# Two groups of the second layer started inside the last blocks of the first, and bias-row steps spread over blocks 10 to 22

## The edit

Three things are changed. On TensorE and ScalarE, `down(0)`, `expert(0)` and `down(1)` with their activations go to the ends of blocks 35, 36 and 37, in bank 7 in place of banks 0 and 1. The remaining turns and `post` products are placed again in the steps after the loop. On VectorE, `split3` becomes `split_step`, one operation per block: the in_group cast goes to block 10, the domain biases' parts to blocks 11 to 15, the row of response biases to 16 and its parts to 17 to 21, two small constants to 22. On the sync queue the transfers of these rows are issued at windows 27, 31 and 34.

```diff
+        DOWN = [bk[7]] * 2 + [bk[0]] * (NQ - 2)
+        EXPERT = [bk[7]] + [bk[1]] * (NQ - 1)
...
 sync, in the loop over windows
+                if w == 27:
+                    sp.wait_ge(s["rsp_done"], 2)
+                    ld(sp, bp_dram, bparts[:, :, :], "bpd_done")
+                if w == 31:
+                    sp.wait_ge(s["bpd_done"], 16)
+                    sp.wait_ge(s["pad_zero"], 2)
+                    ld(sp, brow3[0:3 * H, :, :], ..., "brow3_done")
+                if w == 34:
+                    sp.wait_ge(s["rsp_done"], 3)
+                    for j in range(3):
+                        ld(sp, rb3[j:j + 1, :], rsp[0:1, j, :], "rb3_done")
...
 scalar, in the loop
+                if w == W - 3:
+                    hidden(0)
+                if w == W - 2:
+                    keep(0)
+                if w == W - 1:
+                    hidden(1)
...
 vector
+            def split_step(k, n, full, rest, parts):
+                if n:
+                    dve.wait_ge(s["rsp_step"], 4 * k + n)
+                if n == 0:
+                    dve.tensor_copy(parts[:, 0, :], full).then_inc(s["rsp_step"], 1)
+                elif n == 1:
+                    dve.tensor_tensor(rest[:, 0, :], full, parts[:, 0, :], ALU.subtract).then_inc(s["rsp_step"], 1)
+                elif n == 2:
+                    dve.tensor_copy(parts[:, 1, :], rest[:, 0, :]).then_inc(s["rsp_step"], 1)
+                elif n == 3:
+                    dve.tensor_tensor(rest[:, 1, :], rest[:, 0, :], parts[:, 1, :], ALU.subtract).then_inc(s["rsp_step"], 1)
+                else:
+                    dve.tensor_copy(parts[:, 2, :], rest[:, 1, :]).then_inc(s["rsp_done"], 1)
...
+                if w == 10:
                     dve.wait_ge(s["pad_zero"], 2)
                     dve.tensor_copy(in_group...).then_inc(s["in_group_done"], 1)
-                if w == POST + 1:
+                if 11 <= w <= 15:
                     dve.wait_ge(s["bias_done"], 1)
-                    split3(1, brow[:, :], brest, bparts)
-                if w == POST + 2:
+                    split_step(1, w - 11, brow[:, :], brest, bparts)
+                if w == 16:
                     dve.tensor_tensor(rrow[:, 2, :], rrow[:, 0, :], rrow[:, 1, :], ALU.add).then_inc(s["rrow_a"], 1)
+                if 17 <= w <= 21:
                     dve.wait_ge(s["rrow_a"], 1)
-                    split3(2, rrow[:, 2, :], rrow[:, 3:5, :], rsp)
-                if w == POST + 3:
+                    split_step(2, w - 17, rrow[:, 2, :], rrow[:, 3:5, :], rsp)
+                if w == 22:
                     dve.tensor_scalar(hb2[:, :], gb2, 0.5, None, ALU.mult).then_inc(s["hb2_done"], 1)
...
 tensor, in the loop and after it (post(1) now waits for hid_done 2 where it waited for xT_done NB)
+                if w == W - 3:
+                    down(0)
+                if w == W - 2:
+                    expert(0)
+                if w == W - 1:
+                    down(1)
+
+            residual(0)
+            turn(W - 3)
+            for t in range(NQ):
+                up(t)
+                if t < 2:
+                    turn(W - 2 + t)
+                if t + 1 < NQ:
                     expert(t + 1)
                 if t + 2 < NQ:
                     down(t + 2)
-                if t < 1:
-                    turn(W - 1 + t)
-                if t == -2:
-                    residual(0)
-                if -1 <= t <= 3:
-                    post(t + 2)
+                if t <= 2:
+                    post(t + 1)
+                if t == 3:
+                    post(5)
...
+                if t == 2:
+                    post(4)
```

More of the change, by code:

```diff
@@ L163, in cond_seq_program @@
             shift_done nmr2_done y2_done y2T_done x2T_done pool_done x2k_a x2k_done z_done3 h1_mm h1_done st_mm
-            tanh_done st_done o_done rrow_a rsp_a rsp_b rsp_c rsp_d rsp_done out_done
+            tanh_done st_done o_done rrow_a rsp_step rsp_done out_done
             pad_zero rb3_done hb2_done saf_a saf_done""".split()
@@ L229, in _ @@
                     ld(sp, dw_dram, dG[:, :], "dwd_done")
+                if w == 27:
[4 more added lines that the diff above has]
+                    sp.wait_ge(s["pad_zero"], 2)
+                    ld(sp, brow3[0:3 * H, :, :], bp_dram.rearrange("(i h) k n -> (h k) i n", h=H), "brow3_done")
+                if w == 34:
+                    sp.wait_ge(s["rsp_done"], 3)
+                    for j in range(3):
+                        ld(sp, rb3[j:j + 1, :], rsp[0:1, j, :], "rb3_done")
                 if w == 13:
@@ L234, in _ @@
                     ld(sp, dW[A * h:A * h + A, :, :], dw_dram.rearrange("(h n) (a o) -> h a n o", h=H, a=A)[h], "dW_done")
[L236 to L243, removed]
             sp.wait_ge(s["out_done"], 16 * NQ)
@@ L407, in to_order, with gate_h1, gate_tanh, keep @@
                    .then_inc(s["x1T_done"], 1)
+            def gate_h1(k):
+                act.wait_ge(s["h1_mm"], k + 1)
+                after(act, "st_mm", k - 1)
+                act.activation(h1[:, k % 2, :, :],
+                               GATE[k][:, 0:QB].rearrange("p (b o) -> p b o", o=1).broadcast_to([NP, QB, SO]), ACT.Relu,
+                               bias=gb1, scale=1.0 / S).then_inc(s["h1_done"], 1)
+            def gate_tanh(k):
+                act.wait_ge(s["st_mm"], k + 1)
+                after(act, "st_done", k)
+                act.activation(stg[:, :], STRENGTH[k][:, 64:65], ACT.Tanh, bias=hb2[:, :], scale=0.5)\
+                   .then_inc(s["tanh_done"], 1)
+            def keep(i):
+                act.wait_ge(s["eo_mm"], i + 1)
+                after(act, "up_done", i - 1)
+                act.activation(eo[:, i % 2, :], EXPERT[i][:, 0:H * S], ACT.Copy).then_inc(s["eo_done"], 1)
+            def hidden(i):
+                act.wait_ge(s["down_done"], i + 1)
+                after(act, "eo_mm", i - 1)
+                act.activation(hid[:, i % 2, :], DOWN[i][:, 0:H * S], ACT.Gelu, bias=db4s[:, :]).then_inc(s["hid_done"], 1)
+            def normalize(k):
+                p, r = k % 2, k % NL
+                act.wait_ge(s["nmr2_done"], k + 1)
+                after(act, "y2T_done", k - 1)
+                after(act, "x2k_a", k - 1)
+                for g in range(G):
+                    last = act.activation(y2[:, p, g * D:(g + 1) * D], UP[p][:, g * D:(g + 1) * D], ACT.Identity,
+                                          scale=ln2s[:, r, 1, g:g + 1], bias=ln2s[:, r, 3, g:g + 1])
+                last.then_inc(s["y2_done"], 1)
+            def x2_T(k):
+                act.wait_ge(s["y2T_done"], k + 1)
+                act.activation(x2T[:, k, :], bk[3][:, :], ACT.Identity, scale=lnc[:, 0:1], bias=lnc[:, 1:2])\
+                   .then_inc(s["x2T_done"], 1)
             for w in range(W + 1):
@@ L430, in _ @@
             act.wait_ge(s["hb2_done"], 1)
-            def gate_h1(k):
-                act.wait_ge(s["h1_mm"], k + 1)
-                after(act, "st_mm", k - 1)
-                act.activation(h1[:, k % 2, :, :],
-                               GATE[k][:, 0:QB].rearrange("p (b o) -> p b o", o=1).broadcast_to([NP, QB, SO]), ACT.Relu,
-                               bias=gb1, scale=1.0 / S).then_inc(s["h1_done"], 1)
-            def gate_tanh(k):
-                act.wait_ge(s["st_mm"], k + 1)
-                after(act, "st_done", k)
-                act.activation(stg[:, :], STRENGTH[k][:, 64:65], ACT.Tanh, bias=hb2[:, :], scale=0.5)\
-                   .then_inc(s["tanh_done"], 1)
[L445 to L454, removed]
-            def normalize(k):
-                p, r = k % 2, k % NL
-                act.wait_ge(s["nmr2_done"], k + 1)
-                after(act, "y2T_done", k - 1)
-                after(act, "x2k_a", k - 1)
-                for g in range(G):
-                    last = act.activation(y2[:, p, g * D:(g + 1) * D], UP[p][:, g * D:(g + 1) * D], ACT.Identity,
-                                          scale=ln2s[:, r, 1, g:g + 1], bias=ln2s[:, r, 3, g:g + 1])
-                last.then_inc(s["y2_done"], 1)
-            def x2_T(k):
-                act.wait_ge(s["y2T_done"], k + 1)
-                act.activation(x2T[:, k, :], bk[3][:, :], ACT.Identity, scale=lnc[:, 0:1], bias=lnc[:, 1:2])\
-                   .then_inc(s["x2T_done"], 1)
-            for t in range(-2, NQ):
+            to_order(W - 3)
+            for t in range(NQ):
                 if t >= 1:
                     normalize(t - 1)
-                if 0 <= t + 1 < NQ:
+                if t < 2:
+                    to_order(W - 2 + t)
+                if t + 1 < NQ:
                     keep(t + 1)
@@ L480, in _ @@
                     hidden(t + 2)
-                if t < 1:
-                    to_order(W - 1 + t)
-                if -1 <= t <= 3:
-                    copies(t + 2)
+                if t <= 2:
+                    copies(t + 1)
+                if t == 3:
+                    copies(5)
                 if t >= 4:
@@ L490, in _ @@
```

(52 more changed lines are left out.)

## The program it belongs to

```python
# L0: each group of 4 features is turned by two angles of its sequence
# L1: one of 8 experts per sequence
h = gelu(x @ Wi[e] + bi[e])                 # 128 -> 512
y = layernorm(h @ Wo[e] + bo[e] + x) * gamma[e] + beta[e]
# L2: one of 16 domains per sequence
hid = gelu(y @ down_W.T + down_b)           # 128 -> 32
hid = hid @ expert_W[d].T + expert_b[d] + domain_emb[d]
x = layernorm(hid @ up_W.T + up_b + y) * ln_gamma + ln_beta
# L3: a gate and a low-rank response
U_o, V_o = gram_schmidt(U), gram_schmidt(V) # 32 columns each
basis = U_o @ V_o.T
strength = sigmoid(gate(mean over tokens of x)) * sigmoid(safety)
out = x + strength * (x @ basis @ basis.T[:, :32] @ resp_w.T + resp_b + safety_bias)
```

## Baseline

| | before |
|---|---|
| median of 3 runs | 152.2 us |
| time of the profiled execution | 151.74 us |
| its span | 149.9 us |
| PE (TensorE) busy | 139.2 us (93%) |
| DVE (VectorE) busy | 110.7 us (74%) |
| ACT (ScalarE) busy | 100.4 us (67%) |
| POOL (GpSimd) busy | 96.8 us (65%) |
| chain that ended last, by engine | PE 49%, POOL 20%, DVE 20%, issue 5%, DMA 2% |

### One profiled run, no edit

One profiled execution on the slowest core, in us unless ns is written; L12 is line 12 of the kernel. 1 busy time (PEld: TensorE's weight loads), 2 busy tenths in 40 slices (PEclk: granted clock), 3 DMA queues, 4 the chain that ended last, 5 costly groups with the idle time before them and its releaser, 6 DMA issues.

```text
span 149.9 us, 5050 instructions
## 1 busy us (share of the span) xinstructions
PE 139.2 (93%) x1619; PEld 127.3 (85%) x1619; DVE 110.7 (74%) x536; ACT 100.4 (67%) x309; POOL 96.8 (65%) x199
## 2 busy tenths in 40 slices
PE   5699999999799999999999999999999999999940
PEld 1589799999799999999999999999776778889930
DVE  0788387778979789797897989775346767789970
ACT  3043395786686978788696886866577886668620
POOL 7062258897787977879778778333137668788752
PEclk9999999999999999999999999999999999999998
DMA  5759599898989899997996867830000000212133
GB/s 77 259 117 305 214 267 318 231 334 291 353 259 270 283 242 319 278 298 220 258 349 228 273 213 241 279 94 6 4 0 4 4 0 7 77 72 74 70 140 140
DMA packets 18156, 27.99 MB, mean 187 GB/s; under 512 B 6425, under 2 KB 6866, under 8 KB 18130
## 3 DMA queue, kind: packets, MB, share of 16 engines
q1 hardware_dynamic: 16076, 21.90, 45.7%
q0 software_dynamic: 1584, 5.24, 11.3%
q10 hardware_dynamic: 470, 0.53, 1.7%
HBM read 25.02 MB, written 2.65 MB: 185 GB/s over the span
## 4 chain that ended last, share of the span: by engine, by line
PE 49%; POOL 20%; DVE 20%; issue 5%; DMA 2%; ACT 1%; POOLq 1%; SPq 0%; DVEq 0%
POOL gsv L276 10%; PE bank L895 9%; PE bank L881 9%; PE bank L1032 5%; POOL xg L264 3%; PE bank L1077 3%; DVE Z L679 3%; DVE gsv L676 3%; PE bank L1023 2%; DVE Zp L652 2%; POOL rstd L288 2%; DMA ang<-in_angles 2%; PE bank L903 2%; PE bank L1042 2%; PE bank L849 2%
## 5 line engine op out<-in xcount | busy, mean ns | idle before, releaser
L418 ACT ACTIVATE hT<-bank,vecW 128x128 f32<-128x128 f32 x152 | 43.4, 375 | 2.2 <-PE bank L881 2.0
L881 PE MATMUL bank<-xT,wi 128*128 128x128 f32 x304 | 41.7, 281 | 0.9 <-DMA wi<-in_l_w 0.9
L895 PE MATMUL bank<-wo,hT 128*128 128x128 f32 x304 | 42.2, 282 | 0.0
L881 PEld LDWEIGHTS bank<-xT,wi 128*128 128x128 f32 x304 | 38.0, 196 | 2.1 <-DMA wi<-in_l_w 1.3
L895 PEld LDWEIGHTS bank<-wo,hT 128*128 128x128 f32 x304 | 36.9, 192 | 0.4
L276 POOL TENSOR_TENSOR gsv<-Zp,phalf 64x1 f32<-64x1 f32 x32 | 22.8, 713 | 17.4 <-DVE Zp L652 17.2
L405 ACT ACTIVATE x1T<-bank,vecW 128x128 f32 x38 | 17.5, 460 | 18.9 <-PE bank L903 18.7
L288 POOL TENSOR_TENSOR rstd<-ve,mhalf 128x1 f32<-128x1 f32 x38 | 20.9, 551 | 3.2
L618 DVE SCALAR_TENSOR_TENSOR xr<-xg,tr,xr 128x128 f32<-128x128 f32 x40 | 16.5, 426 | 0.9 <-ACT xr L364 0.9
L667 DVE TENSOR_SCALAR y<-bank,mv,rstd 128x128 f32<-128x128 f32 x38 | 15.1, 397 | 0.6 <-POOL rstd L288 0.6
L264 POOL DMA_INDIRECT xg<-in_x,gi x10 | 10.3, 1030 | 7.3 <-DVE gi L579 4.2
(11 more groups left out here) (215 smaller groups left out, 262.8 us busy)
## 6 DMA issues: line engine op xcount, KB each, us to landing
wi<-in_l_w SPq DMA_DIRECT2D x38, 256.0 KB, 4.1
wo<-in_l_w SPq DMA_DIRECT2D x38, 256.0 KB, 3.9
prm<-in_params SPq DMA_DIRECT2D x1, 852.5 KB, 6.7
dw_by_batch<-dG SPq DMA_DIRECT2D x1, 512.0 KB, 5.4
dW<-dw_by_batch SPq DMA_DIRECT2D x4, 128.0 KB, 4.9
cst<-in_const_f ACTq DMA_DIRECT2D x1, 193.5 KB, 6.7
cst<-in_const_f ACTq DMA_DIRECT2D x1, 182.0 KB, 2.6
xg<-in_x,gi POOLq DMA_INDIRECT x10, 4.3
```

Source lines behind the costliest of these rows:

```text
L418: act.activation(hT[:, w % 2, c * NP:(c + 1) * NP], half(w, c), ACT.Gelu, bias=vecW[:, c, w:w + 1]).then_inc(s["gelu_done"], 1)
L881: last = mm(half(w, c), wi[:, w % NWI, c * D:(c + 1) * D], xT[:, w, :], start=True, stop=True)
L895: last = mm(OT[w % 3][:, 0:NP], hT[:, w % 2, c * NP:(c + 1) * NP], wo[:, w % NWI, c * D:(c + 1) * D], start=False, stop=(c == IC - 1))
```

## On the chip

Slower: a run takes 0.8% more time than it did.

The changed kernel takes 153.22 us (153.01 to 153.56, 4 runs) against 152.06 us; the ratio is 1.008 with a 95% interval of 1.0055 to 1.0105. Timed again beside two of the experiments it took 153.65 us against 152.08 us, a ratio of 1.0119 (1.0093 to 1.0145). The profiled execution took 153.01 us, its span 151.2 us against 149.9 us.

What follows compares the result with a forecast made beforehand. The prediction took the Gram-Schmidt chain on VectorE and GpSimd to bound the first layer's affected blocks, with TensorE inheriting its delay: 152.2 + 1.7 - 0.4 = 153.5 us, range 152.2 to 154.3 us.

Steps and rivals of the forecast that it cites:

- 1.7 us for VectorE's steps: First layer, blocks 10 to 22: small VectorE operations between Z and the shuffle lengthen the Gram-Schmidt chain by 1.7 us.
- 0.4 us in the second layer: Second layer: looser chain behind the normalization wait at 116.35 us, 0.36 us, taken as a 0.4 us gain.
- four casts: Blocks 10, 11, 15 and 19, between Z and the shuffle: each cast moves the next instruction by 0.14 us.
- five subtractions or additions: Blocks 12, 14, 16, 18 and 20, between Z and the shuffle: each costs the chain about 0.20 us.
- the two constants of block 22: Two small VectorE operations in block 22, claimed to cost the chain about 0.15 us together.
- the copy of brow: The one extra VectorE operation between Z and the shuffle before the change, said to cost the chain 0.20 us.
- a gather on GpSimd hides the step: Blocks 13, 17 and 21: GpSimd's gather hides the VectorE step, so these blocks add nothing to the sum.
- TensorE had no lead: At 72.56 us TensorE's transpose starts only after VectorE's y, so TensorE was to inherit the 1.7 us.
- The strongest counter-case: To 95 us TensorE sets the pace, absorbing most of 1.7 us; smoother second layer gives 151.6 us; chance of faster 0.15.

## Looking back

### Why the prediction was right

The forecast was 153.5 us, from 152.2 us plus 1.7 us for VectorE's steps less 0.4 us in the second layer. The measured 153.22 us and, in the second timing of the same kernel, 153.65 us lie on both sides of it.

**The main cause** is that VectorE's small bias operations were put between the update of Z and the shuffle of the next column, in blocks where the Gram-Schmidt chain (shuffle on VectorE, power on GpSimd, four steps on VectorE, Z) sets the pace of the first layer. From block 8's Z to the last it is 53.21 us before and 54.87 us after, 1.66 us more. With only these operations and their transfers moved, and TensorE's order as before, the kernel took 153.47 us, a ratio of 1.0127 (1.0103 to 1.0151). With all of the change but these operations put after the last column it took 151.77 us, 0.9989 (0.9968 to 1.0009) of before, no difference that could be told, and the distance was 53.20 us.

**The terms of the sum.** The forecast priced four casts at 0.14 us, five subtractions or additions at 0.20 us and the two constants of block 22 at 0.15 us: 1.71 us. The slip block by block gives 0.54, 0.98 and 0.12 us: 1.64 us. One price was partly luck: the 0.20 us of a subtraction had only the copy of brow, another operation, behind it, and it came out right (0.19 to 0.20 us). The constants cost 0.12 us, not 0.15 us. It also said that a gather on GpSimd hides the step in blocks 13, 17 and 21; the slip added there is 0. With twelve of the operations two by two in blocks with a gather, and the rest of the change kept, the kernel took 151.94 us, 1.0015 (0.9994 to 1.0037) of before.

What an operation costs such a chain is how far it moves the next one, not its length: a subtraction of 0.27 us moved the chain by 0.20 us, a cast of 0.21 us by 0.14 us. The Trainium skill, in "Perfetto Trace Analysis", section "Per-instruction lifecycle: what the profiler-reported window actually captures", says that the recorded end of a VectorE instruction includes the acknowledgement of its write, while the next may already begin its prefetch when the execution is over. The trace agrees: the statistics start at 67.83 us, 0.06 us before the subtraction that started at 67.62 us has ended (67.89 us).

**TensorE had no lead.** It was busy 93% of the span before and is so after, yet the forecast had it inherit the slip, because one of its transposes had waited 0.2 us for y. It did: its weight loads waited for y 1.3 us in place of 0.2 us, and the first `up` of the second layer began at 108.39 us, not 106.88 us, 1.51 us later. Against the run with the operations in the blocks with a gather, which has the same order of TensorE and the same transfers, the last Z is 1.64 us later and the first `up` 1.65 us later: TensorE passed on the whole slip. The strongest counter-case, that TensorE sets the pace and absorbs the steps, would have given 151.6 us; the 153.47 us with the old order of TensorE refute it.

**The moved products.** The down and domain products in the last blocks were to win only the 0.36 us that TensorE waited for normalization at 116.35 us. That wait is gone after; in both runs that moved VectorE's operations and kept TensorE's old order it is there again. From the last Z to the last `up` it is 42.65 us before and 42.71 and 42.69 us in these two runs, all with the old order. With the new order it is 42.42 and 42.50 us in the changed kernel, timed twice, and 42.39 us with the operations in the blocks with a gather. So 0.2 to 0.3 us came back, less than the 0.4 us of the sum: that term was sized too large, though the wait it was read from did go.

The run with the operations after the last column falls out, with 42.94 us. TensorE waited there 0.75 us for weights before the matmuls at 67.82 us, where the run with the operations in the blocks with a gather waited 0.49 us before those at 67.29 us. From there to 104 us both had a single wait, of 0.2 us, so TensorE stayed late: a transpose of y late in the layer starts at 93.38 us against 92.96 us, though the last Z is 0.12 us earlier. The 0.42 and the 0.12 us make up the 0.55 us between 42.94 and 42.39 us, within rounding. Why the weights came later was not traced.

**What stays open** is the size of the loss to a few tenths: 0.8% and 1.2% were measured for the same kernel, and the Z slip of 1.66 us less 0.23 us makes 1.4 us, between the two. The price of the new order rests on the traces alone, as the times do not tell the runs with the old and the new order apart.

### What to carry to other kernels

When work is spread out "one step per block" to fill an engine that looks idle, ask which chain sets the pace in those blocks, and place the step where another engine holds that chain anyway (here in the blocks with a gather) or after the chain has ended. A TensorE that is busy 93% of the time does not show that it can absorb a delay elsewhere: follow the chain of waits, and compare the starts of one recurring link before and after. A transfer whose data comes late must not stand ahead of prefetches in the same queue.

### What the runs showed that was not expected

A sync queue that waited for a late small transfer held back the weights behind it: no weights were issued from 90.94 to 95.15 us, and TensorE waited 0.55 us for them. With the transfer issued one window later, the same weights were issued at 91.27 us and used at 97.16 us, almost three blocks ahead, without a wait, and the ratio went from 1.0049 (1.003 to 1.0068) to 0.9989 (0.9968 to 1.0009). That is 0.9 us. The traces give most of it: from one transpose of y to the next, around that wait, it is 3.37 us (95.73 to 99.10) against 2.55 us (95.50 to 98.05), 0.82 us for 0.55 us of idle time: the eight matmuls behind the wait took 1.16 us, against 1.06 us without it, and the block lost more than it stood idle.

VectorE operations on one partition are as dear as on 32: a subtraction on 1x128 took 273 ns and one on 32x128 took 271 to 273 ns.
